# Paired scores and a new order in segment attention, and the expert layer's first group prepared within the first cross-attention, in a two-layer decoder on one core

## The chip, the cores and the metric

One core of a Trainium2 chip runs the whole decoder as one program. The metric is the device time of an execution in microseconds (us); of several runs the median counts.

## What is computed

A decoder of two pre-norm layers on x of 8 sequences x 256 tokens x 128 features, float32. Cut to what matters here:

```python
x = x + segment_attention(layernorm(x))   # 16 heads of 64, segments of 64 tokens, 16 memory keys
x = x + cross_attention0(layernorm(x), ctx)
x = x + experts(layernorm(x))             # 8 experts 128 -> 512 -> 128, exact GELU, top 2 of a softmax
x = x + causal_self_attention(layernorm(x))
x = x + cross_attention1(layernorm(x), ctx)
x = x + ternary_ffn(layernorm(x))

# segment attention, per segment and head: RMS norm, q and k rotated
k = concat(memory_k, k)                   # 80 keys for 64 queries
p = softmax(where(mask, q @ k.T / 8, NEG_INF))
out = (p @ concat(memory_v, v)) @ W_out

# experts
w, idx = top_k(softmax(x @ Wg + bg), 2)
y = sum over the two: w * (gelu(x @ W1[e] + b1[e]) @ W2[e] + b2[e])
```

## The kernel before

The stages run one behind the other: preparation, `segment_attention` (L408), the first cross-attention (`attention_stream`, L822, with the one layer cross0), `expert_layer` (L1517), then self-attention and the second cross-attention in one stream, the ternary layer, and the store of x. The tokens lie on the 128 partitions, x stays in on-chip memory, and each engine runs its own list of instructions in program order. A product that has to be exact is made of three products of float32 parts, high x high, high x low and low x high (`product`).

**Segment attention.** One step is one batch (256 tokens, two tiles of 128, four segments); there are eight. The step of batch s does its attention and, ahead of it, batch s+1's projections and the layernorm of batch s+2. A batch has 8 units of attention (`units`: a half of the heads g, a tile t, a row half par) of 4 heads for 128 queries. The order is written by hand in the list `body`, which every engine walks through with its own `do`:

- `scores` is on TensorE one product that writes the mask into a PSUM bank (L773) and 8 score products of 64 x 64 x 80 on top of it (L778); VectorE takes the maximum (L701), ScalarE the exponentials with their sums (L620, four of them, each with a read of the sum).
- `norm` is VectorE's reciprocal (L706) and multiplication (L708); `probsT` four transposes on TensorE (L787) and ScalarE's copy of them (L625).
- `chunk` is a projection of q or k by three products (L761), which VectorE turns into a product with a table and a shuffle (L697, L698), and POOL into two more operations (L565, L570). `v` is three wider products (L753) and ScalarE's copies (L613).
- `pv` is the product with v for two units (L804), `heads` ScalarE's copy of it (L629), `out` the output projection of a tile (L814) and its addition to x (L713). `ln` and `xn` are the layernorm ahead (L661 to L674), `xT` its transposes (L741) and their split (L604, L688).

In slot u of the step stand `scores` of unit u+2, a chunk, `norm` of u+1, `probsT` of u, another chunk. PSUM has two banks for scores, two for probsT, two for the projections (`proj`), one for pv and one for the output (`y`).

**First cross-attention.** `attention_stream` plans a period of 8 slots per batch from fixed lists: exp, max, masks and pv by rule, and between them what `fill[0]` to `fill[7]` name for each slot. Small products (row sums, normalization, the output projection, v) take turns in one PSUM bank, `misc`: each of the uses in `USES` waits until the one before has been read out (`misc_free`).

**Expert layer.** Tokens go through in four groups of 512 (`GROUPS`), each through 8 experts in 4 chunks of 512 hidden units, so 32 slots S of a GELU per group. The weights are loaded in 16 pieces through 4 buffers `raw`, split by ScalarE (`high`) and POOL (`low`). Ahead of a group come layernorm, transposes, router, ranking and the split of the routing weights; they are the items STATS to ROUTE, which `fronts` places in the slots of the group before. For the first group they stand ahead of the loop and in its first slots (`FIRST`).

## Time and profile before

| | us |
|---|---|
| three timed runs | 1264.85, 1272.78, 1274.02 |
| their median | 1272.78 |
| the profiled execution | 1264.68 |
| its span, first to last instruction | 1262.8 |
| segment attention | 30.4 to 317.3 |
| first cross-attention | 318.2 to 529.8 |
| expert layer | 530.8 to 766.2 |
| self-attention and second cross-attention | 767.0 to 1139.6 |
| ternary layer | 1141.0 to 1256.5 |

Over the span TensorE is busy 978.9 us (78%), VectorE 791.7 (63%), ScalarE 681.3 (54%), POOL 412.0 (33%). These shares are means over stages with different limits, so the sections below go by stage. PE is TensorE, DVE VectorE, ACT ScalarE, POOL GpSimd; L with a number is a line of the kernel. A row in order of time has the start and the length in us, the engine, the line, the operation, its output and inputs, and in brackets how long the engine was idle before it and what ended that.

### The profile page before, as it was taken

The page shows a single profiled execution, that of the slowest core. Times are in us where ns is not written, and L with a number is a line of the kernel's source. Part 1 is how long each engine was busy: PE and PEld are TensorE (multiplying, and loading weights), DVE is VectorE, ACT ScalarE, POOL GpSimd, SP SyncE. Part 2 cuts the span into 40 slices and gives each one's busy share as a digit, 9 for nine tenths or more (in the row PEclk, how much of TensorE's full clock was granted, in tenths as well). Part 3 has the DMA queues.
Part 4 walks back from the last instruction along what each step waited for, and adds up shares of the span by engine and source line. Part 5 has one row for each costly group of instructions (what it writes and reads, how often), then busy time and mean ns, then how long its engine had stood idle before and what let it go on. Part 6 is the DMA issues. An engine that isn't in the chain of part 4 may idle for free. (4 is left out here: it accounts for less than half of the span.)

```text
span 1262.8 us, 24943 instructions
## 1 busy us (share of the span) xinstructions
PE 978.9 (78%) x9375; PEld 622.7 (49%) x9377; DVE 791.7 (63%) x2011; ACT 681.3 (54%) x1437; POOL 412.0 (33%) x515
## 2 busy tenths in 40 slices
PE   4599999998378889678999993368778678792783
PEld 3477787786233444356766772123334334441343
DVE  6677777773266677267777765345557567547666
ACT  3266666666225565578778783236555546461221
POOL 0587777776332220044212125021122223101000
PEclk9599999999679999889999996658979889895976
DMA  6300000000232130121000001633423242200001
GB/s 197 36 2 2 2 2 2 2 2 1 36 51 43 29 50 3 35 67 34 2 1 1 1 1 14 68 44 39 54 39 54 41 57 41 39 4 0 1 0 33
DMA packets 53040, 35.70 MB, mean 28 GB/s; under 512 B 12679, under 2 KB 49724, under 8 KB 52924
## 3 DMA queue, kind: packets, MB, share of 16 engines
q1 hardware_dynamic: 50812, 32.59, 15.6%
q8 instruction: 74, 1.21, 0.4%
q10 hardware_dynamic: 2112, 1.55, 0.4%
q14 instruction: 42, 0.34, 0.1%
HBM read 11.51 MB, written 1.05 MB: 10 GB/s over the span
## 5 line engine op out<-in xcount | busy, mean ns | idle before, releaser
L1301 DVE TENSOR_REDUCE self_peak<-self_scores 128x4 f32<-128x1024 f32 (+1 forms) x96 | 116.5, 1222 | 98.1 <-PE self_scores L1352 98.0
L1210 ACT ACTIVATE self_probs<-self_scores 128x1024 f32<-128x1024 f32 x96 | 98.2, 1023 | 98.2 <-PE self_scores L1352 96.6
L620 ACT ACTIVATE seg_probs<-seg_scores,seg_neg_peak 128x80 f32<-128x80 f32 x256 | 80.4, 327 | 75.1 <-DVE seg_neg_peak L701 74.3
L1789 DVE TENSOR_TENSOR moe_h_low<-moe_h,moe_h_high 128x512 fp32r<-128x512 f32 x128 | 86.9, 687 | 50.8 <-ACT moe_h_high L1696 50.3
L565 POOL TENSOR_TENSOR seg_swapped<-seg_swapped,table 128x256 f32<-128x256 f32 x128 | 100.6, 786 | 16.3 <-DVE seg_swapped L698 16.3
L1301 DVE TENSOR_REDUCE cross_peak<-cross_scores 128x4 f32<-128x1024 f32 x64 | 77.9, 1224 | 38.6 <-PE cross_scores L1352 37.6
L1687 ACT ACTIVATE moe_h<-moe_h,b 128x512 f32<-128x512 f32 x128 | 84.4, 659 | 23.3 <-PE moe_h L1843 19.3
L1210 ACT ACTIVATE cross_probs<-cross_scores 128x1024 f32<-128x1024 f32 x64 | 65.3, 1023 | 49.5 <-PE cross_scores L1352 49.3
L1657 POOL TENSOR_TENSOR moe_acc<-moe_scaled,moe_acc 128x512 f32<-128x512 f32 x28 | 36.2, 1293 | 130.8 <-DVE moe_scaled L1801 130.7
L1696 ACT ACTIVATE moe_h_high<-moe_h 128x512 fp32r<-128x512 f32 x128 | 76.7, 599 | 4.1
L1485 PE MATMUL self_pv<-self_probs,values 128*32 128x128 f32 (+1 forms) x1024 | 67.8, 364 | 1.1 <-ACT self_o_cols L1214 1.1
L1885 PE MATMUL moe_y<-moe_h_high,moe_w_high 128*128 128x512 f32 x128 | 56.0, 438 | 10.2 <-DVE moe_h_low L1789 10.1
L761 PE MATMUL seg_proj<-seg_xT_high,seg_w_high 128*128 128x256 f32 x128 | 51.0, 398 | 10.0 <-DVE seg_xT_low L688 5.6
L1444 PE MATMUL self_scores<-stack 51*128 51x128 bf16 (+1 forms) x512 | 40.8, 262 | 22.2 <-DMA stack<-self_peak_rows 22.0
L698 DVE STREAM_SHUFFLE seg_swapped<-seg_proj 128x256 f32<-128x256 f32 x128 | 56.5, 442 | 0.0
L697 DVE TENSOR_TENSOR seg_term<-seg_proj,table 128x256 f32<-128x256 f32 x128 | 53.0, 414 | 4.7 <-PE seg_proj L761 1.9
L1843 PE MATMUL moe_h<-moe_xT_high,moe_w_high 128*128 128x512 f32 x128 | 52.7, 412 | 3.1 <-DVE moe_xT_low L1735 1.7
L1412 PE MATMUL self_scores<-stack 48*128 48x256 bf16 (+1 forms) x512 | 42.2, 269 | 15.8 <-DVE stack L1289 12.1
L620 ACT ACTIVATION_READ_ACCUMULATOR seg_probs<-seg_scores,seg_neg_peak 128x1 f32 x256 | 52.2, 204 | 0.0
L1843 PE MATMUL moe_h<-moe_xT_high,moe_w_low 128*128 128x512 f32 x128 | 51.6, 403 | 0.0
L1843 PE MATMUL moe_h<-moe_xT_low,moe_w_high 128*128 128x512 f32 x128 | 51.0, 399 | 0.0
L1885 PE MATMUL moe_y<-moe_h_high,moe_w_low 128*128 128x512 f32 x128 | 50.8, 397 | 0.0
(411 smaller groups left out, 2716.1 us busy)
## 6 DMA issues: line engine op xcount, KB each, us to landing
stack<-cross_part SPq DMA_DIRECT2D x96, 64.0 KB
self_raw<-self_part SPq DMA_DIRECT2D x96, 64.0 KB
stack<-self_part SPq DMA_DIRECT2D x96, 64.0 KB
moe_raw<-in_L_ffn_W SPq DMA_DIRECT2D x16, 256.0 KB, 2.9
stack<-in_L_attn_W_qkv SPq DMA_DIRECT2D x6, 256.0 KB, 4.8
self_v_raw<-self_vT SPq DMA_DIRECT2D x16, 64.0 KB
out<-x SPq DMA_DIRECT2D x1, 1024.0 KB, 5.1
self_y_raw<-self_oT_own SPq DMA_DIRECT2D x32, 24.0 KB
```

Source lines behind the costliest of these rows:

```text
L565: pool.tensor_tensor(swapped[:, r, :], swapped[:, r, :], chip["seg_sin"], ALU.mult).then_inc(sin_ready, 1)
L620: ins = act.activation(probs[:, r, i, :], scores[n % 2][:, A_KEYS * i:A_KEYS * i + A_KEYS], ACT.Exp, bias=neg_peak[:, r, i:i + 1], accum_o ...
L697: dve.tensor_tensor(term[:, r, :], heads, chip["seg_cos"], ALU.mult)
L698: dve.stream_shuffle(swapped[:, r, :], heads, [i ^ 1 for i in range(32)]).then_inc(proj_free[bank], 1)
L1210: act.activation(probs[:, u % RING, :], pairs[pair_of["exp", g, n]][:], ACT.Exp, scale=w["scale"])\
L1301: dve.reduce_max(to, heads, AX.X).then_inc(max_free, 1)
L1485: ins = mm(pv[32 * i:32 * i + 32, c + q0:c + 256], values[:, g % 2, k2, h, :], src, start=(k2 == 0 and (c == 0 or not causal)), stop=(k2 = ...
L1687: act.activation(h_ps[S % RING][:], h_ps[S % RING][:], ACT.Gelu, bias=chip["b1"][:, S % SLOTS:S % SLOTS + 1])\
L1696: act.activation(h_part[0][:, S % RING, :], h_ps[S % RING][:], ACT.Copy).then_inc(h_high, 1)
L1789: dve.tensor_tensor(h_part[1][:, S % RING, :], h_ps[S % RING][:], h_part[0][:, S % RING, :], ALU.subtract)\
L1843: ins = mm(h_ps[S % RING][:], w_part[i][:, n, 128 * c:128 * c + 128], xT_part[j][:, q % 2, :], start=(k == 0), stop=(k == 2))
L1885: ins = mm(y_ps[E % 2][:], w_part[i][:, 2 * (E % EXPERTS) + 1, 128 * c:128 * c + 128], h_part[j][:, S % RING, :], start=(c == 0 and k == 0 ...
```

## The change

Two parts, in one edit.

Segment attention: the scores of two units that differ only in the row half `par` become one step `pair` of four mask products of 64 x 64 and 16 score products, in which the two row halves and the two column halves of the array alternate. Scores get four PSUM banks instead of two; probsT has one instead of two, and `out` takes turns with chunks, v and xT in the two `proj` banks. The list of a step is written anew:

```diff
-    body, at = [("ln", 2, 0)], 0
+    body = [("ln", 2, 0)]
     for u in range(NU):
-        mine, at = products[at:at + in_slot[u]], at + in_slot[u]
+        body.append(("probsT", 0, u))
+        if u % 2 == 0:
+            body.append(("pair", 0, u + 2) if u + 2 < NU else ("pair", 1, u + 2 - NU))
         body.append(("scores", 0, u + 2) if u + 2 < NU else ("scores", 1, u + 2 - NU))
         if u in (3, 5, 7):
             body.append(("heads", 0, (u - 3) // 2))
-        body += mine[:1]
+        if u < NU - 1:
+            body.append(("chunk", 1, 2 * u))
         body.append(("norm", 0, u + 1) if u + 1 < NU else ("norm", 1, 0))
-        body.append(("probsT", 0, u))
-        body += mine[1:]
         if u == 1:
             body.append(("xn", 2, 0))
+        if u < NU - 1:
+            body.append(("chunk", 1, 2 * u + 1))
+        if u % 2:
+            body.append(("v", 1, u // 2))
         if u in (2, 4, 6):
             body.append(("pv", 0, u // 2 - 1))
-    body += [products[at], products[at + 1], ("pv", 0, 3), ("out", 0, 0), ("heads", 0, 3)] + products[at + 2:] + [("out", 0, 1), ("xT", 2, 0)]
+    body += [("pv", 0, 3), ("chunk", 1, NCH - 2), ("out", 0, 0), ("heads", 0, 3), ("chunk", 1, NCH - 1), ("out", 0, 1), ("xT", 2, 0)]
...
-                        mm(bank[:, 0:4 * A_KEYS], ident_b[:], chip["seg_mask_b"][:].rearrange("p i k -> p (i k)"),
-                           start=True, stop=False)
+                        for sg in range(2):
+                            for par in range(2):
+                                rows = slice(64 * par, 64 * par + 64)
+                                mm(banks[par][64 * sg:64 * sg + 64, 0:4 * A_KEYS], ident_b[rows, rows], mask[rows, :],
+                                   start=True, stop=False)
                         for i in range(4):
                             for sg in range(2):
-                                seg = 2 * t + sg
-                                ins = mm(bank[64 * sg:64 * sg + 64, A_KEYS * i:A_KEYS * i + A_KEYS],
...
+                                for par in range(2):
+                                    seg, r = 2 * t + sg, 64 * par
+                                    ins = mm(banks[par][64 * sg:64 * sg + 64, A_KEYS * i:A_KEYS * i + A_KEYS],
...
-                        ins.then_inc(scores_full, 1)
+                        ins.then_inc(scores_full, 2)
```

TensorE's list, in the middle of a step. Before, rows of a chunk (`seg_proj`), the transposes (`seg_pT`), a chunk, the scores of one unit, a chunk and the next transposes:

```order
L761 MATMUL seg_proj<-seg_xT_high,seg_w_high 128x256
L761 MATMUL seg_proj<-seg_xT_low,seg_w_high 128x256
L761 MATMUL seg_proj<-seg_xT_high,seg_w_low 128x256
L773 MATMUL seg_scores<-seg_mask_b,ident_b 128x320
L778 MATMUL seg_scores<-seg_k,seg_q 64x80 x8
L761 MATMUL seg_proj<-seg_xT_high,seg_w_high 128x256
L761 MATMUL seg_proj<-seg_xT_low,seg_w_high 128x256
L761 MATMUL seg_proj<-seg_xT_high,seg_w_low 128x256
L787 MATMUL seg_pT<-table,seg_probs 80x128 x4
```

And of the change:

```order
L758 MATMUL seg_proj<-seg_w_low,seg_xT_high 128x512
L797 MATMUL seg_pT<-table,seg_probs 80x128 x4
L782 MATMUL seg_scores<-seg_mask_b,ident_b 64x320 x4
L788 MATMUL seg_scores<-seg_k,seg_q 64x80 x16
L766 MATMUL seg_proj<-seg_xT_high,seg_w_high 128x256
L766 MATMUL seg_proj<-seg_xT_low,seg_w_high 128x256
L766 MATMUL seg_proj<-seg_xT_high,seg_w_low 128x256
```

The transposes moved to the head of the slot, ahead of the scores and of both chunks, and the scores of two units stand in one place.

First cross-attention and expert layer: the first group's layernorm, transposes, router, ranking and routing, the transposed output bias b2T, the table `pick`, the loads of the first 8 weight pieces and the split of the first four are taken out of `expert_layer` and become steps m_* in the fill lists of the first cross-attention, each for chosen batches (`EXPERT`). In the expert layer the weights' highs move one slot earlier (S % 4 in 0, 1 instead of 1, 2), and the first expert's routing row is spread in slot 3 like the others', not in slot 6.

```diff
+        fill[0] += [("m_load", 0), ("m_stats", 0), ("m_split", 0)]
+        fill[1] += [("m_b2", 0), ("m_route", 0)]
+        fill[2] += [("m_xn", 0), ("m_weight", 0)]
+        fill[3] += [("m_xT", 0)]
+        fill[5] += [("m_logits", 0), ("m_next", 0)]
+        fill[6] += [("m_probs", 0)]
+        fill[7] += [("m_rank", 0)]
...
+    EXPERT = {"m_load": (1,), "m_b2": (2,), "m_weight": (2, 3, 4, 5), "m_next": (6,), "m_stats": (4,), "m_xn": (4,), "m_xT": (4,),
+              "m_logits": (4,), "m_probs": (4,), "m_rank": (4,), "m_split": (5,), "m_route": (5,)}
+    USES = ("rows", "norm0", "norm1", "v", "v_rows", "oT", "y", "m_b2", "m_xT", "m_logits", "m_route")
...
+                    if what == "m_b2":
+                        nc.tensor.transpose(misc[:, 0:EXPERTS], chip["b2"][:], ident[0:EXPERTS, 0:EXPERTS]).then_inc(misc_full, 1)
+                    elif what == "m_xT":
+                        pe.wait_ge(m_ready["xn"], 1)
+                        for t in range(GT):
+                            ins = nc.tensor.transpose(misc[:, 128 * t:128 * t + 128], moe["xn"][:, t, :], ident)
+                        ins.then_inc(misc_full, 1)
...
-                nc.tensor.transpose(route_wide[:, 0:EXPERTS], chip["b2"][:], ident[0:EXPERTS, 0:EXPERTS]).then_inc(b2_full, 1)
-                front(XT, 0)
-                up(0)
-                front(LOGITS, 0)
-                for S in range(1, AHEAD):
+                for S in range(AHEAD):
                     up(S)
```

TensorE's list in the cross-attention of batch 4, after the change: the output projection of an earlier batch and the added transposes, and, some rows later, the row sums and the first of the eight router products, with what follows them:

```order
L1649 MATMUL cross_misc<-cross_w_out,cross_oT 128x128 x2
L1496 MATMUL cross_misc<-table,moe_xn 128x128 x4
L1593 MATMUL cross_scores<-stack 128x256 x4
...
L1641 MATMUL cross_misc<-table,cross_o_cols 128x128 x4
L1502 MATMUL cross_misc<-moe_router_part,moe_xT_high 128x16
L1502 MATMUL cross_misc<-moe_router_part,moe_xT_low 128x16
```

Both added products stand right behind another use of the same bank. The head of the expert layer, before and then of the change:

```order
L1857 MATMUL moe_route_wide<-table,b 128x8
L1820 MATMUL moe_out<-table,moe_xn 128x128 x4
L1843 MATMUL moe_h<-moe_xT_high,moe_w_high 128x512
L1843 MATMUL moe_h<-moe_xT_low,moe_w_high 128x512
L1843 MATMUL moe_h<-moe_xT_high,moe_w_low 128x512
L1828 MATMUL moe_out<-moe_router_part,moe_xT_high 128x16
```

```order
L1649 MATMUL cross_misc<-cross_w_out,cross_oT 128x128 x2
L1087 UNCONDITIONAL_BRANCH
L1948 UNCONDITIONAL_BRANCH
L1981 MATMUL moe_h<-moe_xT_high,moe_w_first_high 128x512
L1981 MATMUL moe_h<-moe_xT_low,moe_w_first_high 128x512
```

The bias, the transposes and the router products are gone from there; the first product of the layer is that of the first expert.

## Rows read from the trace of the kernel before

**Rows 1.** Stretches: length, busy PE, PEld, DVE, ACT, POOL, PEclk, DMA share, GB/s
```profile
134.46:166.32 31.86, 30.77 (x392) 25.27 (x391) 23.22 (x82) 21.72 (x86) 25.06 (x33) 1.00 0.01 2
...
428.71:450.40 21.69, 19.12 (x222) 8.80 (x222) 15.20 (x35) 12.72 (x18) 5.57 (x8) 1.00 0.25 39
530.80:545.60 14.80, 9.54 (x28) 7.69 (x29) 5.61 (x27) 10.26 (x15) 6.14 (x5) 0.50 0.44 114
603.80:657.50 53.70, 51.52 (x221) 37.80 (x220) 41.20 (x81) 42.64 (x69) 10.62 (x10) 1.00 0.00 1
```

**Rows 2.** Order of time, TensorE, a unit of scores and the chunk behind it
```profile
171.50 0.31 PE L773 MATMUL seg_scores<-seg_mask_b,ident_b 128*128 128x320 bf16 x1
...
172.45 0.39 PE L761 MATMUL seg_proj<-seg_xT_high,seg_w_high 128*128 128x256 f32 x1
```

**Rows 3.** Order of time, TensorE, masks of the first cross-attention
```profile
402.86 0.40 PE L1352 MATMUL cross_scores<-mask_k_swapped,ident_b 64*64 64x512 bf16 x2
...
403.10 0.38 PE L1352 MATMUL cross_scores<-mask_q_swapped,ident_b 64*64 64x512 bf16 x2
```

**Rows 4.** Order of time, TensorE and VectorE in segment attention
```profile
137.74 0.17 DVE L706 RECIPROCAL seg_inv_sum<-seg_sums 128x4 f32<-128x4 f32 x1
...
173.34 1.57 DVE L674 TENSOR_SCALAR seg_xn<-x,seg_mean_var,seg_rstd 128x128 f32<-128x128 f32 x2
...
263.40 0.36 PE L761 MATMUL seg_proj<-seg_xT_high,seg_w_high 128*128 128x256 f32 x1 [0.34 <-DVE seg_xT_low L688]
...
263.83 0.60 PE L787 MATMUL seg_pT<-table,seg_probs 128*80 128x128 f32 x4
264.19 0.37 PE L761 MATMUL seg_proj<-seg_xT_high,seg_w_high 128*128 128x256 f32 x1
...
264.11 0.42 DVE L697 TENSOR_TENSOR seg_term<-seg_proj,table 128x256 f32<-128x256 f32 x1 [0.45 <-PE seg_proj L761]
...
264.79 0.17 DVE L706 RECIPROCAL seg_inv_sum<-seg_sums 128x4 f32<-128x4 f32 x1
...
306.47 0.49 DVE L708 TENSOR_TENSOR seg_probs<-seg_probs,seg_inv_sum 128x320 f32<-128x320 f32 x1
...
307.11 0.61 PE L787 MATMUL seg_pT<-table,seg_probs 128*80 128x128 f32 x4 [0.73 <-DVE seg_probs L708]
```

**Rows 5.** Order of time, TensorE at a step's end, ScalarE in mid-step
```profile
160.17 1.15 PE L804 MATMUL seg_pv<-seg_probsT,stack 80*64 80x64 f32 x32
161.25 2.05 PE L814 MATMUL seg_y<-seg_w_out,seg_oT 128*128 128x128 f32 x16
...
163.06 0.48 PE L753 MATMUL seg_proj<-seg_w_high,seg_xT_high 128*128 128x512 f32 x1
...
185.89 0.33 ACT L620 ACTIVATE seg_probs<-seg_scores,seg_neg_peak 128x80 f32<-128x80 f32 x1 [0.52 <-DVE seg_neg_peak L701]
...
187.12 0.59 ACT L625 ACTIVATE seg_probsT<-seg_pT 80x512 f32<-80x512 f32 x1
```

**Rows 6.** Order of time, a use of the misc bank in the first cross-attention
```profile
430.83 0.66 PE L1492 MATMUL cross_misc<-table,cross_o_cols 128*128 128x128 f32 x4
...
432.40 0.35 DVE L1324 TENSOR_TENSOR cross_o<-cross_misc,cross_inv_sum 128x64 f32<-128x64 f32 x2
```

**Rows 7.** Groups by line, 530 to 556: count, busy us, mean ns, idle
```profile
L1751 DVE TENSOR_TENSOR moe_above<-moe_probs 128x256 f32<-128x256 f32 x1 | 1.5, 1530 | 0.0
...
L1820 PE MATMUL moe_out<-table,moe_xn 128*128 128x128 f32 x4 | 1.1, 435 | 3.6 <-DVE moe_xn L1731 3.6
```

**Rows 8.** Order of time, ScalarE, GELUs of the expert layer's first slots
```profile
539.07 0.66 ACT L1687 ACTIVATE moe_h<-moe_h,b 128x512 f32<-128x512 f32 x1 [1.23 <-PE moe_h L1843]
...
544.25 0.66 ACT L1687 ACTIVATE moe_h<-moe_h,b 128x512 f32<-128x512 f32 x1
...
550.02 0.66 ACT L1687 ACTIVATE moe_h<-moe_h,b 128x512 f32<-128x512 f32 x1
...
555.35 0.63 ACT L1687 ACTIVATE moe_h<-moe_h,b 128x512 f32<-128x512 f32 x1
```

More of the change, by code:

```diff
@@ L458, in segment_attention @@
     proj_uses = []
-    run(lambda what, n, s: proj_uses.append((what, n, s)) if what in ("chunk", "v", "xT") else None)
+    run(lambda what, n, s: proj_uses.append((what, n, s)) if what in ("chunk", "v", "xT", "out") else None)
     PROJ = {use: m for m, use in enumerate(proj_uses)}
@@ L710, in do @@
                     elif what == "out":
-                        dve.wait_ge(y_full, s * GT + n + 1)
+                        bank, times = proj_filled(what, n, s)
+                        dve.wait_ge(proj_full[bank], times)
                         row = x[:, s * GT + n, :]
-                        dve.tensor_tensor(row, row, y[:, 0:D], ALU.add).then_inc(y_free, 1)
+                        dve.tensor_tensor(row, row, proj[bank][:, 0:D], ALU.add).then_inc(proj_free[bank], 1)
                 run(do)
@@ L763, in do @@
                         ins.then_inc(proj_full[bank], 1)
-                    elif what == "scores":
-                        g, t, par = units[n]
-                        bank, r = scores[n % 2], 64 * par
+                    elif what == "pair":
+                        g, t, _ = units[n]
+                        banks = [scores[(n + par) % 4] for par in range(2)]
                         pe.wait_ge(term_used, s * NCH + (g + 1) * NCH // 2)
@@ L900, in skipped @@
             return True
+        if what in EXPERT:
+            return g not in EXPERT[what]
         if what in ONLY_OWN:
@@ L998, in attention_stream @@
             yT = sb("yT", [128, Y_GROUP, SEQ])
+        if not causal:
+            moe = chip["moe"]
+            m_ready = {k: sem("m_" + k) for k in ("stats", "rstd", "xn", "high", "low", "logits", "exp", "parts", "router", "small",
+                                                  "w_high", "w_low", "chain")}
+            tok01 = x[:, 0:GT, :]
         pairs = [pb(f"scores{i}", [128, 1024]) for i in range(3)]
@@ L1085, in do @@
                                 sp.dma_start(to[at:at + 8, rows], src).then_inc(stack_in[b], 16)
+                    elif what == "m_load":
+                        for i in range(RAW):
+                            load_expert(sp, chip, i)
+                    elif what == "m_next":
+                        for i in range(RAW):
+                            sp.wait_ge(m_ready["w_low"], i + 1)
+                            load_expert(sp, chip, RAW + i)
                     elif what == "v_spread":
@@ L1239, in _, with link @@
             def _(dve):
+                chain = [0]
+                def link(ins):
+                    chain[0] += 1
+                    ins.then_inc(m_ready["chain"], 1)
+                    dve.wait_ge(m_ready["chain"], chain[0])
                 def do(what, n, g):
@@ L1514, in attention_stream, with expert_tensors, sb, load_expert @@
         release(nc, sems)
+GROUP = 512
+GT = GROUP // 128
+RAW = 4
+PARTS = 3
+def expert_tensors(nc, ctx, chip):
+    def sb(name, shape, dt=F32):
+        return ctx.enter_context(nc.sbuf_tensor("moe_" + name, shape, dt))
+    m = chip["moe"] = {}
+    m["w_first"] = [sb(f"w_first_{p}", [128, 4, HID], F32R) for p in ("high", "low")]
+    m["raw"] = sb("raw", [128, RAW, HID])
+    m["xT_part"] = [sb(f"xT_{p}", [128, 2, GROUP], F32R) for p in ("high", "low")]
+    m["route"] = sb("route", [PARTS * EXPERTS, 2, GROUP], BF16)
+    m["pick"] = sb("pick", [PARTS * EXPERTS, EXPERTS, 128], BF16)
+    m["pick_small"] = sb("pick_small", [PARTS * EXPERTS, EXPERTS])
+    m["b2T"] = sb("b2T", [128, EXPERTS])
+    m["router_part"] = sb("router_part", [128, 2 * EXPERTS], F32R)
+    for name, shape in (("stats", [6]), ("mean_var", [2]), ("var_eps", []), ("rstd", []), ("xn", [D]), ("logits", [EXPERTS]),
+                        ("peak", [1]), ("probs", [EXPERTS]), ("total", [1]), ("above", [EXPERTS, EXPERTS]),
+                        ("same", [EXPERTS, EXPERTS]), ("rank", [EXPERTS]), ("weight", [EXPERTS])):
+        m[name] = sb(name, [128, GT] + shape)
+    m["parts"] = sb("parts", [128, GT, PARTS, EXPERTS], BF16)
+    m["raw_in"] = [nc.alloc_semaphore(f"moe_raw_in{i}") for i in range(RAW)]
+def load_expert(sp, chip, n):
+    a, m = chip["a"], chip["moe"]
+    e, r = n // 2, n % RAW
+    if n % 2 == 0:
+        sp.dma_start(m["raw"][:, r, :], a["L0_ffn_W1"][e]).then_inc(m["raw_in"][r], 16)
+    else:
+        sp.dma_start(m["raw"][:, r, :].rearrange("p (c d) -> p c d", c=CHUNKS),
+                     a["L0_ffn_W2"][e].rearrange("(c p) d -> p c d", p=128)).then_inc(m["raw_in"][r], 16)
 def expert_layer(nc, chip):
-    a = chip["a"]
-    GROUP = 512
-    GT = GROUP // 128
     GROUPS = TILES // GT
@@ L1596, in expert_layer @@
         route_ps = out_ps[:, 0:GROUP // 2].bitcast(BF16)[0:PARTS * EXPERTS]
[L1598 removed]
+        sems.extend(raw_in)
         w_high, w_low = sem("w_high"), sem("w_low")
```

303 lines of the change are left out of this document (174 added, 129 removed).

## The prediction

> **What bounds the kernel now.** Read first the table by stage, then inside a stage the engine rows in order of time. In the segment stage [rows 1] a batch takes 31.86 us and TensorE is busy 30.77 of them, POOL 25.06, VectorE 23.22, ScalarE 21.72: TensorE sets the pace and little else waits. Six of the eight batches are such periods. In the first cross-attention a batch takes 21.69 us with TensorE busy 19.12, VectorE 15.20, ScalarE 12.72: TensorE again, but with 2.6 us of small waits. At the front of the expert layer (530.80 to 545.60) nothing is full: TensorE is busy 9.54 of 14.80 us, at a granted clock of 0.50, that is 1.2 GHz, because it waits for statistics, transposes and weights one after the other. A steady expert group (603.80 to 657.50) takes 53.70 us for 32 slots, 1.68 us each [rows 1]. So the change works on three different limits, and I price them apart.
>
> **Segment, the pair.** Before, one unit of scores costs TensorE 172.45 - 171.50 = 0.95 us from the mask to the next chunk [rows 2], and there are eight in a batch. The pair does two units in one go, with the two row halves and the two column halves of the array at once. That four 64x64 quarters do run side by side is seen for bf16 in the cross masks: four products are under way from 402.86, and the next four start at 403.10, 0.24 us later for 512 columns [rows 3]. For the fp32 score products no row shows it. From below a pair costs one unit, 0.95; from above two, 1.90. I take 0.95, the nearest row being the masks. That takes 4 x 0.95 = 3.8 us of TensorE's work from a batch: 30.77 becomes 27.0.
>
> A rule of the Trainium skill speaks against taking the 3.8 us as won: in "TensorEngine Tiling (Array Packing)", Performance Considerations, PSUM Bottleneck, packing speeds TensorE up but not the emptying of PSUM, which may then set the pace. The trace agrees that VectorE, ScalarE and POOL keep their 23.22, 21.72 and 25.06 us. By that rule alone a period could still fall to POOL's 25.06; the sum below goes another way, by the chain of waits.
>
> **Segment, the new order.** What decides is the chain that the new list makes. In a slot u TensorE now stands at probsT(u) first, which waits for norm(u) on VectorE; behind it stand the pair (even slots) and chunk 2u; VectorE has chunk 2u's two operations ahead of norm(u+1); and probsT(u+1) waits for that. Before, norm(u+1) came on TensorE's list ahead of probsT(u) with no such ring, and VectorE could run one chunk behind. Round the ring, by [rows 4]: transposes to next chunk 264.19 - 263.83 = 0.36; chunk start to VectorE's first operation 264.11 - 263.40 = 0.71; that to the reciprocal 264.79 - 264.11 = 0.68; the reciprocal 0.17; multiplication's start to the transposes' start 307.11 - 306.47 = 0.64. Sum 2.56 in an odd slot; in an even slot the pair stands in it, 3.51. TensorE's own work in a slot is less (odd: 0.36, two chunks of 0.43, a v product), so the ring is what counts. VectorE's other work, one maximum and the second chunk's two operations, fits beside it, except xn in slot 1: 1.57 us in the steady state [rows 4]; the next even slot has room for about half, so + 0.8.
>
> Slots 1 to 6 give 3 x 2.56 + 3 x 3.51 = 18.2. The ring begins when norm(1) does: before, 137.74 - 134.46 = 3.28 after the step's start [rows 1, 4], which I keep. So norm(7) begins at 3.28 + 18.2 + 0.8 = 22.3. Behind it, by [rows 4, 5]: norm and hop 0.17 + 0.64; transposes 0.36; then ScalarE, whose list has the copy of probsT (0.59), the four exponentials of the last scores (187.12 - 185.89 = 1.23) and only then the heads copy (about 0.6), for which pv 3 waits; pv 161.25 - 160.17 = 1.08; two chunks at 0.43; two output products at 163.06 - 161.25 = 1.81; and four hops of about 0.15. Sum 9.75. A period is 32.0 against 31.86: the 3.8 us that TensorE is spared come back as its waiting. Six periods: + 0.9; the prologue's pair, - 0.9. **Segment: nothing.** Ends: - 27 (seven steps at 28, see rival A) and + 26 (rival B).
>
> **First cross-attention, what it takes in.** Four of the added steps (b2, xT, logits, route) need the one misc bank of PSUM right behind another use of it, so TensorE stands until VectorE has emptied it. A use like that holds the bank from 430.83 to 432.40 + 0.35 = 432.75 [rows 6]; less the 0.4 of its own products, 1.5 us: 4 x 1.5 = 6.0. TensorE's own new work: the transposes (1.1 us at the half clock [rows 7], so 0.55), eight small router products and the route transposes, taken as about 1.5 more: together 2. VectorE gets some 8 us within the one batch g = 4 (the comparison alone 1.53 [rows 7]) against 21.69 - 15.20 = 6.5 free there; ScalarE and POOL have room in every batch for one weight piece each, and the four 256 KB weight loads go to SP's queue ahead of the stack copies of the same batch, where the transfers have the cover of a batch. I take 6 + 2 = **+ 8**; below, + 2, if the waits fall into the 2.6 us that TensorE idles anyway; above, + 16, if all of VectorE's 8 us come on top.
>
> **Expert layer, what it loses.** The first GELU starts at 539.07, 8.3 us after the layer begins; with everything at hand it needs only three products at the half clock and a hop, 1.6 us: 6.7 gained. The second follows at 544.25, 5.2 later instead of 1.7, since two table loads and an Exp stand between: 3.5. Slot 5 to slot 6, 550.02 to 555.35, is the wait for the routing: 5.3 instead of 1.7, 3.6 [rows 8]. Some 2.5 more goes in the slots up to the steady 1.68. Sum 16.3. Against it: the clock is at 0.50 in this stretch [rows 1], and dense products now stand right in it. A slot's six products take 1.26 us at 2.4 GHz and 2.5 at 1.2 GHz, so some four slots lose about 0.85 each: - 3.4. **- 13**, from - 8 (the clock stays low to 546, or the later weights come late) to - 16.
>
> **Sum.** 0 + 8 - 13 = - 5 on the profiled execution's 1264.68 us: 1259.7. The three timed runs lie 0.2 to 9.3 us above that execution and their median, 1272.78, 8.1 above; I add half of it, 4: **1264 us**. One per cent of the median, 12.7 us, is about what a measurement of this kernel tells from no change.
>
> **The rivals.** *A, the ring is covered and TensorE (27.0) or POOL (25.06) stays the bound.* For: the rows of the ring are taken where engines were idle, and VectorE may overlap more than I allow. Against: each link of it is a wait in program order. A period of 28 gives 7 x - 3.9 = - 27: 1237. *B, slower: the fp32 score products of the two row halves do not run side by side.* Place: the pair in every even slot, which is in the ring; price up to 0.95 for each of 28 pairs behind the first: + 26, 1290; at half of it + 13, 1277. It decides as soon as a pair takes over 1.4 us. For: no fp32 row with four quarters; against: the masks. *C, the cross-attention pays more than the expert layer gains* (+ 16 against - 8): + 8, 1276. For: one bank for seven kinds of use; against: the room in VectorE's other batches. *D, the clock falls in the segment.* The new step is busy 27.0 of 32.0, 84%; the cross-attention at 88% is granted 1.00, the expert front at 64% is granted 0.50 [rows 1]. One step at 1.2 GHz would cost some 54 - 32 = 22 us: 1286. "TensorE: Matmul & The Clock Gate" of the Trainium skill, Part 1, says that activity is what releases the throttle; by that rule the added waiting could bring it back, and the row at 88% says that little idling does not.
>
> **How the numbers follow.** My forecast (1252 to 1276) has 0.45, A 0.25, B 0.15, C 0.10, D 0.05. Below 1260 lie A and a quarter of the forecast: faster 0.36. Above 1285.5 lie some three quarters of B (0.11), D (0.04) and a fifth of C (0.02): slower 0.17. Between: 0.47. The range for 8 in 10 runs from A's 1237 to D's 1286.
>
> **What would show it.** Right: in the segment steps TensorE's busy time falls to about 27 in a period of about 32, with idle time ahead of L797 put down to VectorE's probabilities (seg_probs); a pair of 0.95 from L782 to the chunk; cross-attention batches of 21.7 except two or three that are 2 to 5 longer; the first GELU 1.6 us after the layer's start and no gap of 5. Wrong: segment periods of 28 to 29 (A), a pair of 1.4 or more (B), or a granted clock under 1.00 in the steps (D).

## The result: slower by 1.9 per cent

The changed kernel takes 1293.05 us (median of four runs, 1284.46 to 1298.63) against 1271.49 us of the kernel before (four runs, 1264.85 to 1274.02): a ratio of 1.0194, 95% interval 1.015 to 1.0238. The prediction, 1264 us in a range of 1237 to 1286, missed.

The profiled execution of the change took 1298.63 us, the longest of its four; it is 33.95 us above the profiled execution of before (1264.68), which is below all the timed runs of that kernel. The stages below so add up to more than the 21.6 us between the medians. From the ends of the stages in the two traces:

| stage | before | change | difference | forecast |
|---|---|---|---|---|
| up to the end of segment attention | 317.28 | 346.27 | + 29.0 | 0 |
| first cross-attention (to its last addition to x) | 212.1 | 224.8 | + 12.7 | + 8 |
| expert layer (to the first work of the next stage) | 237.8 | 227.6 | - 10.2 | - 13 |
| the rest of the span | 495.7 | 497.9 | + 2.2 | 0 |

So the two terms on the second part had the right sign and were 3 to 5 us off; the loss is in segment attention. Its steps in the table of stretches, after (length, busy PE, PEld, DVE, ACT, POOL, granted clock, DMA):

```profile
69.61:107.99 38.38, 30.46 (x399) 25.89 (x399) 25.25 (x81) 23.10 (x87) 24.78 (x33) 0.87 0.01 2
107.99:144.97 36.98, 29.12 (x400) 25.07 (x399) 24.91 (x82) 22.11 (x85) 25.29 (x33) 0.91 0.01 2
144.97:180.61 35.64, 27.66 (x400) 23.53 (x399) 24.90 (x82) 22.12 (x85) 25.62 (x34) 0.95 0.01 2
180.61:214.70 34.09, 26.12 (x400) 22.04 (x399) 24.91 (x82) 22.12 (x85) 25.43 (x34) 1.00 0.01 2
214.70:247.54 32.84, 26.12 (x400) 22.10 (x399) 23.43 (x82) 22.10 (x85) 25.93 (x34) 1.00 0.01 2
247.54:281.63 34.09, 26.12 (x400) 22.04 (x399) 24.92 (x82) 22.12 (x85) 25.43 (x34) 1.00 0.01 2
281.63:314.00 32.37, 24.64 (x366) 20.36 (x365) 22.31 (x68) 22.13 (x85) 22.10 (x29) 0.89 0.01 2
314.00:346.30 32.30, 25.70 (x336) 22.50 (x334) 9.82 (x30) 14.21 (x60) 16.93 (x8) 0.79 0.01 2
```

Two things are to be seen. Where the clock is 1.00, TensorE's work did fall, from 30.77 [rows 1] to 26.12, and the step still grew from 31.86 to 33.67 in the mean: 1.8 us, some 11 over six steps. And the clock is not 1.00 in the first three steps, which take 8.7 us more than 34.09 each would, nor in the last two, which together take 64.6 instead of 55.4: 9.2 more (the last two rows cut this stretch in halves). In the first three steps TensorE's busy time is 8.9 us above 3 x 26.12, which is about as much as these steps are longer: the slower clock lengthens the same work.

An even slot of the ring in the change, in order of time, TensorE first:

```profile
194.84 0.60 PE L797 MATMUL seg_pT<-table,seg_probs 128*80 128x128 f32 x4
195.37 0.33 PE L782 MATMUL seg_scores<-seg_mask_b,ident_b 64*64 64x320 bf16 x4
195.53 0.72 PE L788 MATMUL seg_scores<-seg_k,seg_q 64*64 64x80 f32 x32
196.19 0.38 PE L766 MATMUL seg_proj<-seg_xT_high,seg_w_high 128*128 128x256 f32 x1
...
199.00 0.61 PE L797 MATMUL seg_pT<-table,seg_probs 128*80 128x128 f32 x4 [0.78 <-DVE seg_probs L712]
```

and VectorE's and POOL's share of it:

```profile
196.90 0.42 DVE L701 TENSOR_TENSOR seg_term<-seg_proj,table 128x256 f32<-128x256 f32 x1
...
197.59 0.16 DVE L710 RECIPROCAL seg_inv_sum<-seg_sums 128x4 f32<-128x4 f32 x1
197.78 0.73 POOL L569 TENSOR_TENSOR seg_swapped<-seg_swapped,table 128x256 f32<-128x256 f32 x1 [0.23 <-DVE seg_swapped L702]
197.79 1.06 DVE L712 TENSOR_TENSOR seg_probs<-seg_probs,seg_inv_sum 128x320 f32<-128x320 f32 x1
```

The ring runs as it was written down: transposes, pair, chunk, VectorE's operations, reciprocal, multiplication, the next transposes, which TensorE waits for. From 194.84 to 199.00 it takes 4.16 us where 3.51 was forecast. The pair is faster than thought, 196.19 - 195.37 = 0.82; the four fp32 quarters do run side by side. But from the transposes to the pair's mask there pass 0.53 us, not the 0.36 to a chunk [rows 4], and the multiplication takes 1.06 us, not 0.49 [rows 4].

The traces tell when the multiplication is long. POOL's rotation operation (L569) starts 0.01 us ahead of it, and the multiplication ends 0.35 us after that operation has ended. Of the 64 multiplications of the change, 20 start while no rotation operation of POOL runs, and each takes 0.49 us; of the other 44, all but one end about 0.35 us after the operation in flight, or take 0.49 if that is longer, and 20 so take 1.05 to 1.07. In the trace of before two do. The new list brings this about: the chunk's shuffle (L702), which releases POOL, now stands directly ahead of the reciprocal and the multiplication. The step of 32.84 us in the table shows the price: its eight multiplications take 4.5 us together, and 6.0 in the steps of 34.09.

In the cross-attention, three of the four added uses of the misc bank, TensorE:

```profile
504.21 0.66 PE L1496 MATMUL cross_misc<-table,moe_xn 128*128 128x128 f32 x4 [1.91 <-DVE x L1461]
...
511.76 0.28 PE L1502 MATMUL cross_misc<-moe_router_part,moe_xT_high 128*128 128x16 f32 x1 [1.32 <-DVE cross_o L1453]
...
523.37 0.39 PE L1508 MATMUL cross_misc<-ident_b,moe_parts 128*24 128x128 bf16 x4 [1.81 <-DVE cross_o L1453]
```

1.91, 1.32 and 1.81 us of idle TensorE, put down to VectorE's reading of the use before, and 1.32 at the fourth (452.38): the 1.5 of the prediction. And the front of the expert layer, ScalarE:

```profile
574.23 0.66 ACT L1842 ACTIVATE moe_h<-moe_h,b 128x512 f32<-128x512 f32 x1 [0.41 <-PE moe_h L1981]
...
575.94 0.65 ACT L1842 ACTIVATE moe_h<-moe_h,b 128x512 f32<-128x512 f32 x1
```

The first GELU starts 1.65 us after the layer's first product (572.58) and the second 1.7 later; before, the first came 8.3 us after the layer's start and the second 5.2 later [rows 8].

### The profile page after: what moved, and what is told of

Read it like the earlier page. It is cut to its first block and busy times, and to the rows that moved or that the text cites. A ratio compares the mean times of both kernels' runs of the same rounds, so it can differ in the third digit from the quotient of the medians.

```text
span 1296.6 us, 24998 instructions
## 1 busy us (share of the span) xinstructions
PE 973.4 (75%) x9441; PEld 619.8 (48%) x9441; DVE 802.3 (62%) x2011; ACT 682.1 (53%) x1435; POOL 415.3 (32%) x515
## 3 DMA queue, kind: packets, MB, share of 16 engines
q8 instruction: 74, 1.21, 0.4%
q10 hardware_dynamic: 2112, 1.55, 0.4%
HBM read 11.51 MB, written 1.05 MB: 10 GB/s over the span
## 5 line engine op out<-in xcount | busy, mean ns | idle before, releaser
L569 POOL TENSOR_TENSOR seg_swapped<-seg_swapped,table 128x256 f32<-128x256 f32 x128 | 99.9, 781 | 57.8 <-DVE seg_swapped L702 57.3
L624 ACT ACTIVATE seg_probs<-seg_scores,seg_neg_peak 128x80 f32<-128x80 f32 x256 | 79.7, 323 | 27.4 <-DVE seg_neg_peak L705 26.5
L797 PE MATMUL seg_pT<-table,seg_probs 128*80 128x128 f32 x256 | 39.4, 277 | 30.5 <-DVE seg_probs L712 29.8
L629 ACT ACTIVATE seg_probsT<-seg_pT 80x512 f32<-80x512 f32 x64 | 38.1, 595 | 45.6 <-PE seg_pT L797 45.0
L702 DVE STREAM_SHUFFLE seg_swapped<-seg_proj 128x256 f32<-128x256 f32 x128 | 56.5, 441 | 0.0
L766 PE MATMUL seg_proj<-seg_xT_high,seg_w_high 128*128 128x256 f32 x128 | 47.5, 371 | 9.6 <-DVE seg_swapped L702 6.2
L574 POOL TENSOR_TENSOR seg_k<-seg_term,seg_swapped 128x256 f32<-128x256 f32 x64 | 50.2, 784 | 5.0
L574 POOL TENSOR_TENSOR seg_q<-seg_term,seg_swapped 128x256 f32<-128x256 f32 x64 | 49.6, 774 | 5.0
L2017 PE MATMUL moe_y<-moe_h_high,moe_w_high 128*128 128x512 f32 x96 | 42.4, 441 | 8.3 <-DVE moe_h_low L1928 8.0
```

The lines of the kernel that those rows point to most:

```text
L569: pool.tensor_tensor(swapped[:, r, :], swapped[:, r, :], chip["seg_sin"], ALU.mult).then_inc(sin_ready, 1)
L574: pool.tensor_tensor(dst, term[:, r, :].rearrange("p (s t) -> p s t", t=SEG), swapped[:, r, :].rearrange("p (s t) -> p s t", t=SEG), ALU.a ...
L624: ins = act.activation(probs[:, r, i, :], scores[n % 4][:, A_KEYS * i:A_KEYS * i + A_KEYS], ACT.Exp, bias=neg_peak[:, r, i:i + 1], accum_o ...
L702: dve.stream_shuffle(swapped[:, r, :], heads, [i ^ 1 for i in range(32)]).then_inc(proj_free[bank], 1)
L766: ins = mm(proj[bank][:, 0:SEQ], w_part[i][:, at:at + 128], xT_part[j][:, b, :], start=(k_ == 0), stop=(k_ == 2))
```

## The experiments

The theory from the trace of the change: the ring (probsT at the head of the slot) sets the step; the waiting in it lets the granted clock fall. Rivals: the smaller number of PSUM banks; the pair itself; VectorE; an action of one part on the other. Ratios are against the kernel before on the same chip. Steps are compared at a clock of 1.00, from one profile each.

**The two parts apart.** `e1_segment_only`: `segment_attention` of the change in the kernel before.

> The kernel before with the changed segment attention alone. If the segment stage is where the time goes (the trace of the change: its end at 346.3 instead of 317.3), this run is about 29 us slower than before, 1300, slower than the whole change by some 5. Rival, that the first cross-attention's 12.7 us more follow from what the segment left behind (clock): then its cross-attention is longer here too, at least 5 us over the 212 of before.

Measured: 1290.2 us, ratio 1.0178 (1.0093 to 1.0263). Segment attention ends at 339.24, 22.0 later than before in its own profile; the cross-attention takes its old time (551.59 - 339.24 = 212.35 to the last addition). The segment stage is where the time goes, and it doesn't slow the stage behind it. That it ends 7 us earlier here than in the change, with the same code, goes with the clock: two steps at 0.95 and four at 1.00, which take 34.1 each; so the run is 10 us under the 1300 expected. The segment code of before varies too: in two other profiles it ends at 321.49 (`e2_experts_only`) and 320.28 (`e8_free_misc_slots`), with 0.83 and 0.88 in its last stretch.

`e2_experts_only`: `segment_attention` of before in the change.

> The change without its segment attention: the order and scores of before, the expert front inside the first cross-attention. If the two parts do not act on each other: cross-attention + 12.7, experts - 10.3, so + 2 us, within 0.5 per cent of before. Rival, that the cross-attention's loss follows from the slower segment: then it is shorter than before by 5 to 10 us.

Measured: 1269.56 us, ratio 0.999 (0.9952 to 1.0028); cross-attention 224.3, 12.2 more than before. No action of one part on the other shows, and the second is worth nothing as it stands: what the expert layer gains the cross-attention pays.

**The ring and what stands behind it.** `e3_pair_old_order`: the pair in the order of before.

```diff
-        body.append(("probsT", 0, u))
...
-        if u < NU - 1:
-            body.append(("chunk", 1, 2 * u))
+        body.append(products[2 * u])
         body.append(("norm", 0, u + 1) if u + 1 < NU else ("norm", 1, 0))
+        body.append(("probsT", 0, u))
+        body.append(products[2 * u + 1])
...
-        if u % 2:
-            body.append(("v", 1, u // 2))
...
-    body += [("pv", 0, 3), ("chunk", 1, NCH - 2), ("out", 0, 0), ("heads", 0, 3), ("chunk", 1, NCH - 1), ("out", 0, 1), ("xT", 2, 0)]
+    body += [products[NCH], products[NCH + 1], ("pv", 0, 3), ("out", 0, 0), ("heads", 0, 3)] + products[NCH + 2:] + [("out", 0, 1), ("xT", 2, 0)]
```

> The change with the pair kept and the order of before around it (norm of u+1 ahead of probsT of u on every list; PSUM banks as in the change). Theory ring (probsT at the head of the slot closes a ring TensorE - VectorE - TensorE): the ring is gone, segment steps at 29 to 31 us with TensorE at 26, clock 1.00; total 1250 to 1265. Rival banks (one probsT bank, output products in the projection banks cost the time): steps stay at 33 or more. Rival pair (the pair itself is slow): likewise.

Measured: 1265.25 us, ratio 0.9975 (0.9938 to 1.0012), steps of 32.04 at clock 1.00. Without the ring the loss is gone; but the 29 to 31 us did not come, though TensorE is busy only 27.4 us. The table of stretches, the slots of a step and its end apart, says why. Before:

```profile
134.46:157.30 22.84, 22.36 (x315) 18.30 (x314) 21.05 (x74) 14.71 (x70) 19.07 (x25) 1.00 0.01 3
157.30:166.32 9.02, 8.41 (x80) 6.98 (x79) 2.17 (x9) 7.01 (x18) 5.99 (x9) 1.00 0.00 0
```

and with the pair in the old order:

```profile
135.09:157.80 22.71, 19.13 (x324) 15.72 (x322) 21.51 (x77) 14.86 (x71) 18.95 (x25) 1.00 0.01 3
157.80:167.13 9.33, 8.26 (x77) 6.68 (x77) 1.57 (x6) 6.80 (x16) 6.20 (x9) 1.00 0.01 2
```

In the slots VectorE is busy 21.05 of 22.84 us before; at the step's end, behind the last chunk, it is busy 2.17 of 9.02. The mean over the step, 23.22 of 31.86 [rows 1], hides that. TensorE and VectorE are both nearly full in the slots; TensorE's work fell by 3.2 us there and the slots by 0.13. The single probsT bank makes TensorE wait 1.6 us a step there for ScalarE's copy; with VectorE busy 21.51 of 22.71 at most 1.2 us could have come of that.

`e10_before_xn_at_the_end`: the kernel before with xn (VectorE) moved out of slot 1, to behind pv 3.

> The kernel before with xn alone moved to the step's end. The prediction read the steps of before as TensorE's: then nothing changes (31.8 to 31.9 a step). Theory, that in the slots VectorE (21.05 of 22.84 us) and TensorE (22.36) are both full: 0.3 to 0.6 less a step, as TensorE has no more to give, total 0 to 4 less. Rival VectorE alone: 1.3 to 1.6 less a step, total 8 to 10 less.

Measured: 1268.32 us, ratio 0.9987 (0.9957 to 1.0016): no difference that the runs show. The steps are 31.13 in the profile, 0.7 less than 31.86; six of them make 4 us, which the interval holds. A load taken from VectorE alone shortens a step that the prediction had read as TensorE's, by a little more than expected.

`e6_probsT_later`: the change with only probsT moved back; v products and the two late chunks stay.

```diff
-        body.append(("probsT", 0, u))
...
         body.append(("norm", 0, u + 1) if u + 1 < NU else ("norm", 1, 0))
+        body.append(("probsT", 0, u))
```

> The change with one line moved: probsT of u behind norm of u+1, where it stood before. v products stay in the odd slots and two chunks at the step's end, pair and PSUM banks as in the change. Theory ring plus VectorE: the ring is gone, and VectorE, which fills the slots, has two chunks less in them than in the old order (14 instead of 16): steps of 30 to 31 us, total 1250 to 1258. Rival VectorE alone sets it and the ring cost nothing: 33 to 34 as in the change. Rival banks: 32 or more.

Measured: 1274.8 us, ratio 1.0053 (1.0024 to 1.0083), steps of 32.17 at clock 1.00. The ring is worth 33.67 - 32.17 = 1.5 us a step, but 30 to 31 was too low: a miss, as VectorE still has xn in the slots (the next run shows it). The 32.17 alone would also have suited the rival of the banks; the next run keeps the banks and falls below it. Over the whole stage this one line counts for far more than 1.5 us a step: segment attention ends at 322.14, 24.1 us earlier than in the change's profile and 4.9 later than in that of before. Three steps were still at 0.95, but the last two took 54.4 instead of 64.6.

`e7_xn_at_the_end`: that, and xn at the step's end.

```diff
-        if u == 1:
-            body.append(("xn", 2, 0))
...
-    body += [("pv", 0, 3), ("chunk", 1, NCH - 2), ("out", 0, 0), ...
+    body += [("pv", 0, 3), ("chunk", 1, NCH - 2), ("xn", 2, 0), ("out", 0, 0), ...
```

> As the run with probsT later, and xn (1.4 to 1.6 us of VectorE in the slots, 0.7 where POOL is idle) moved from slot 1 to the end of the step, where VectorE waits. Theory VectorE: steps 1.0 to 1.5 us shorter than there, 29 to 29.5; total about 8 to 10 us less. Rival TensorE or ScalarE is the bound by then: less than 0.5 us a step.

Measured: 1263.73 us, ratio 0.9967 (0.9944 to 0.999); steps of 30.57, 1.6 less, the whole run 11 less. VectorE it was, though 29 to 29.5 was missed, as the run before stood at 32.17. Its gain is not xn alone: the eight multiplications take 4.0 us a step here and 5.2 there. A step:

```profile
167.20:190.50 23.30, 20.98 (x330) 16.86 (x328) 19.74 (x73) 18.47 (x79) 20.08 (x26) 1.00 0.01 2
190.50:197.77 7.27, 5.71 (x70) 5.50 (x71) 2.77 (x9) 2.97 (x8) 5.37 (x9) 1.00 0.01 2
```

`e9_change_xn_at_the_end`: the change with xn moved by the same edit, the ring kept.

> The change with xn alone moved from slot 1 to the step's end; probsT stays at the head of the slot. Theory: the ring costs time by itself, beside VectorE's load: steps at clock 1.00 of 32.0 to 32.6 (33.7 less 1.1 to 1.7), so 1.5 to 2 above the run with probsT later and xn at the end (30.57); total 1275 to 1282. Rival, that xn in the ring was all of the loss: 30.6 as there, total about 1264.

Measured: 1289.23 us, ratio 1.0164 (1.0108 to 1.022): above the expected range. Its steps are 34.09, but at a clock of 0.95:

```profile
176.43:210.52 34.09, 27.63 (x401) 23.62 (x400) 23.25 (x82) 22.03 (x85) 25.72 (x34) 0.95 0.01 2
```

A step at 0.95 is 1.55 longer than one at 1.00 in the change (35.64 against 34.09); less that, these would be about 32.5, an estimate. By that the ring costs 1.5 to 2 us a step by itself, with xn or without. In this profile the clock fell in all six steps; in the change, which has the ring too, in three. That xn was all of the loss is refuted: 25 us lie between this run and `e7_xn_at_the_end`, which differs from it in the place of probsT alone.

`e5_pair_behind_chunk`: the change with the pair, and with it the maximum and exponentials, moved.

```diff
+        if u < NU - 1:
+            body.append(("chunk", 1, 2 * u))
         if u % 2 == 0:
             body.append(("pair", 0, u + 2) if u + 2 < NU else ("pair", 1, u + 2 - NU))
+        body.append(("norm", 0, u + 1) if u + 1 < NU else ("norm", 1, 0))
         body.append(("scores", 0, u + 2) if u + 2 < NU else ("scores", 1, u + 2 - NU))
...
-        if u < NU - 1:
-            body.append(("chunk", 1, 2 * u))
-        body.append(("norm", 0, u + 1) if u + 1 < NU else ("norm", 1, 0))
```

> The change with the pair one place later in even slots, behind chunk 2u, and the maximum and exponentials behind norm. Theory ring: the pair (0.98 us in the ring with its tile change) leaves the ring of the even slots, which falls from 4.16 to about 3.2; four even slots a step, so steps of about 30 us at clock 1.00, total 20 to 25 below the change, about 1268. Rival VectorE (it is busy 21.4 of 25.3 us in the slots already): even slots fall by 0.3 to 0.5 only, steps of 32 to 33.

Measured: 1319.02 us, ratio 1.041 (1.0362 to 1.0459): 50 us off, the worst of all. Two things had been moved at once. On VectorE the maximum now stands behind norm; by the lists ScalarE's exponentials then come late, the copies of v behind them too, and with them a projection bank, for which TensorE's chunk waits:

```profile
165.51 0.39 PE L766 MATMUL seg_proj<-seg_xT_high,seg_w_high 128*128 128x256 f32 x1 [0.80 <-ACT seg_v L617]
...
168.23 0.42 DVE L701 TENSOR_TENSOR seg_term<-seg_proj,table 128x256 f32<-128x256 f32 x1 [1.21 <-PE seg_proj L766]
```

That reads as a second ring, through ScalarE and the two banks; it was not switched off by a run. TensorE's wait ahead of the last pv product grew as well, to 2.8 us from 1.7, and all six steps were below 1.00 (0.88 to 0.96). What the pair's place alone costs, this run doesn't tell.

`e12_unpaired`: the run with xn at the end, but unit by unit as before, in the same four banks.

```diff
-                    elif what == "pair":
-                        g, t, _ = units[n]
-                        banks = [scores[(n + par) % 4] for par in range(2)]
+                    elif what == "scores":
+                        g, t, par = units[n]
+                        bank, r = scores[n % 4], 64 * par
...
-                        ins.then_inc(scores_full, 2)
+                        ins.then_inc(scores_full, 1)
```

> The run with probsT later and xn at the end, but with the scores unit by unit as before (one mask product of 128 x 128, eight score products), in the same four banks and the same order. Theory: with VectorE relieved TensorE's 3.5 us count: its work is 30.3 us a step, steps of 31.3 to 31.8 instead of 30.57, total 5 to 8 more. Rival: the pair is worth nothing, as VectorE and the chain at the step's end set the time: steps of 30.6 to 30.9.

Measured: 1290.13 us, ratio 1.0154 (1.0097 to 1.0212); steps of 33.34 at clock 1.00 against 30.57. In this order the pair is worth 2.8 us a step and, by the two ratios, 24 us in all, more than expected. Not all of that is TensorE's work: unpaired, the eight multiplications take 5.5 us a step instead of 4.0, and four of the six steps were below 1.00. Nor is this the best order without the pair: `e10_before_xn_at_the_end` has steps of 31.13, so that pair and new order together gain 0.56 us a step on it. In the order of before the pair was worth nothing (32.04 against 31.86).

**The clock.** `e4_kept_busy`: the change with five extra products ahead of each odd chunk.

```diff
+                            for _ in range(5 if n % 2 else 0):
+                                mm(proj[bank][:, 0:SEQ], w_part[0][:, at:at + 128], xT_part[0][:, b, :], start=True, stop=True)
                             for k_, (i, j) in enumerate(product):
```

> The change with five extra products ahead of every second chunk in segment attention (the chunk's first product repeated and overwritten; results the same): some 0.6 us more work for TensorE per slot, in time in which it only waits. Theory clock (the waiting lets the granted clock fall in steps 1 to 3 and in the last two): clock 1.00 in all steps, steps of 33 to 35 us, the segment 10 to 18 us shorter than in the change although work was added, total 1275 to 1285. Rival, that the ring alone sets the time and the clock follows from something else: no gain, or 4 to 8 us longer.

Measured: 1301.28 us, ratio 1.0265 (1.0185 to 1.0344): no gain. Its profile shows steps like these at 1.00, and the last one before the end:

```profile
139.31:173.66 34.35, 30.45 (x440) 26.53 (x439) 24.95 (x82) 22.09 (x85) 25.44 (x34) 1.00 0.01 2
...
242.33:278.27 35.94, 32.02 (x441) 28.11 (x440) 24.95 (x82) 22.08 (x85) 25.44 (x34) 0.95 0.01 2
```

Five of six steps were granted 1.00, and the segment ended 3.9 us earlier than in the change's profile, but 3.1 later than with the segment part alone, where four of six were at 1.00 with no filling. As a cure it failed. It does show that TensorE only waited: 30.43 instead of 26.12 us of work a step, and the steps at 1.00 grew by 0.25 us alone.

The traces show where the clock falls. This wait stands in a step of the change that kept 1.00, and in one that did not:

```profile
208.89 1.15 PE L814 MATMUL seg_pv<-seg_probsT,seg_v 80*64 80x64 f32 x32 [1.69 <-ACT seg_oT L633]
...
173.23 1.44 PE L814 MATMUL seg_pv<-seg_probsT,stack 80*64 80x64 f32 x32 [1.70 <-ACT seg_oT L633]
```

It is TensorE's wait at the step's end, ahead of the last pv product, for ScalarE's copy of the heads. In the second case the granted clock is 1.00 from 165 to 173.5 and 0.50, that is 1.2 GHz, from 174 to 177. In the profile with xn moved in the change (`e9_change_xn_at_the_end`) the last five of the six steps fall right behind this same wait (1.68 to 1.70 us), in the runs with probsT later and without the pair most falls come next to the wait of 1.5 to 1.75 us in the same place. The ring's own waits are shorter, 0.8. So it is rather this wait than the ring that the fall follows, and the added products, which stand ahead of the chunks, left it as it was (1.69 us at 270.60, behind which that profile's one step fell). In the four profiles that have segment attention with unpaired scores and the step's end of before, TensorE has no such wait, and the first six steps of each stayed at 1.00. With the pair in the old order, two of the six steps fell in the slots, next to waits of 0.5 to 0.7 us only, so this wait is not all of it. That it is the cause of the others was not tried.

**The misc bank.** `e8_free_misc_slots`: segment attention of before, and the four uses in the slots that have no use of their own.

```diff
-        fill[1] += [("m_b2", 0), ("m_route", 0)]
-        fill[3] += [("m_xT", 0)]
-        fill[5] += [("m_logits", 0), ("m_next", 0)]
-        fill[6] += [("m_probs", 0)]
-        fill[7] += [("m_rank", 0)]
+        fill[1] += [("m_rank", 0)]
+        fill[5] += [("m_next", 0)]
+        fill[6] += [("m_b2", 0), ("m_xT", 0), ("m_route", 0)]
+        fill[7] += [("m_logits", 0)]
```

(with m_probs in slot 0, m_split in slot 2, and m_probs and m_rank a batch later).

> The segment attention of before with the expert front inside the first cross-attention, its four uses of the misc bank moved to slots 6 and 7 of the period, which have no use of their own (probs, rank, split, route one batch later). Theory waits (1.3 to 1.9 us of TensorE at each of four uses): the cross-attention takes 218 to 220 us instead of 224.3 (run with the expert front alone), total 4 to 6 us less than there. Rival VectorE (8 us in one batch): it stays within 1.5 us of 224.

Measured: 1256.25 us, ratio 0.9919 (0.9885 to 0.9952), 13 less than the expert front alone, or 9 by the two ratios, which are from different chips; the cross-attention takes 536.05 - 320.28 = 215.8 us to its last addition, 8.5 less, more than expected. The batch that held three of the uses, with the expert front alone:

```profile
478.45:504.08 25.63, 21.07 (x248) 9.81 (x252) 16.89 (x41) 12.02 (x17) 1.27 (x1) 0.93 0.08 11
```

and with the uses moved (two of the three; the third stands in the next batch, 17.23 us against 17.42):

```profile
474.28:494.64 20.36, 18.83 (x240) 9.02 (x234) 17.15 (x42) 12.71 (x17) 1.27 (x1) 1.00 0.10 14
```

The waits fall to 0.31 us at most, and the clock is at 1.00 again. VectorE's work in that batch is the same and does not hold it up.

**Both mended.** `e11_both_mended`: pair, probsT later, xn at the end, and the misc uses moved.

> Pair, probsT later, xn at the step's end, and the misc uses in slots 6 and 7. If the two parts add up: segment steps of 30.6, cross-attention of 215 to 217 us, total 8 to 10 below the run with xn at the end (1263.7) and so 1252 to 1256, under the kernel before by 0.9 to 1.3 per cent. Rival, that the clock takes one of them back: 1257 to 1262.

Measured: 1251.56 us, ratio 0.9859 (0.9814 to 0.9903), faster than the kernel before by 1.4 per cent and than the change by about 3. The time is just below the expected range, the ratio a little better. Steps of 30.6 at clock 1.00 and a cross-attention of 216.3, as expected; three of six steps were still below 1.00:

```profile
101.90:135.81 33.91, 30.00 (x400) 25.30 (x399) 22.92 (x82) 21.41 (x85) 25.29 (x33) 0.90 0.01 2
...
198.51:229.10 30.59, 26.70 (x400) 22.36 (x399) 22.51 (x82) 21.41 (x85) 25.47 (x34) 1.00 0.01 2
```

## Why the prediction was wrong

- **What bounds the kernel now: half right.** "TensorE sets the pace and little else waits" came from the mean over a step. In the slots VectorE was nearly as full. The pair in the old order shows it: 3.4 us of TensorE's work gone, nothing gained.
- **The pair: the size was off, in its favour.** 0.82 us instead of 0.95, TensorE 26.12 us a step instead of 27.0. Rival B is refuted.
- **The ring: the mechanism was right, its size too small.** 4.16 us in an even slot instead of 3.51. The term that fails is the multiplication with its hop (the time until the next engine starts): 199.00 - 197.79 = 1.21 instead of 0.64, which is 0.57 of the 0.65. The hop to the pair, 0.53 instead of 0.36, and the shorter pair nearly cancel. Odd slots came out at 2.72 (2.56 forecast), norm(7) at 23.9 after the step's start (22.3), the end at 34.09 (32.0) or 32.84. The start, 3.27 us (3.28), was right. The 0.49 in the multiplication's term was taken from a row [rows 4] in which POOL was at no such work; the longer time was in the trace of before, directly behind the reciprocal that the same sum uses:

```profile
264.98 0.73 POOL L565 TENSOR_TENSOR seg_swapped<-seg_swapped,table 128x256 f32<-128x256 f32 x1 [5.85 <-DVE seg_swapped L698]
264.99 1.07 DVE L708 TENSOR_TENSOR seg_probs<-seg_probs,seg_inv_sum 128x320 f32<-128x320 f32 x1
```

- **"Segment: nothing": the step that failed.** Some 11 of its 29 us are the ring's undersized terms. The other 18 stand in steps with a clock below 1.00, three early ones and the last two, on which the forecast had nothing at all: rival D had one step in it and a chance of 0.05. Its 22 us come near the 18 by luck: no step ran at 1.2 GHz throughout, five of eight ran partly at it. The argument against D was that the cross-attention keeps 1.00 at 88% busy; a step of the change at 1.00 is 77% busy (26.12 of 34.09), not 84%, since the ring was longer. The busy share alone does not tell, though: without the pair TensorE is 91% busy (30.30 of 33.34), and four of six steps fell. The sum had the wait for the heads copy, behind which the clock falls, as a term of the step's end, but gave it no price in clock. Moving probsT back took 24.1 of the 29 us away, most of the part with the clock among them.
- **The Trainium skill's rules.** "TensorEngine Tiling (Array Packing)", Performance Considerations, PSUM Bottleneck, held better than the sum: VectorE, which does much of the emptying, was a limit in the slots. I had weighed it against whole-step means and so left it out. "TensorE: Matmul & The Clock Gate", Part 1, says that activity releases the throttle; the steps of the change agree with it in direction (three of six at 0.87 to 0.95, where before all six were at 1.00), and so does the run with added products (one of six), without a gain in time.
- **Cross-attention, + 8: right in mechanism, low in size.** + 12.7. The four waits of 1.9, 1.3, 1.8 and 1.3 us, 6.4 in all, are the 6.0 of the sum; what was missing is that two batches then ran at 0.92 and 0.93. One batch took 8.3 us more (25.68 against 17.43), where two or three by 2 to 5 were forecast. Moving the uses to free slots took away 8.5 us, so VectorE's 8 us, the upper end, cost at most the other 4.
- **Experts, - 13: - 10.2.** The front went as said, 6.5 us of the 6.7. The first group went from 64.7 to 59.7 us from its first GELU, 5.0 where the terms left 6.2, and the third group took 1.4 more, at a granted clock of 0.97.

Still open: what decides which steps are granted less. The same segment code had two steps below 1.00 in one profile and three in another, the filled one another pattern, and the wait that the falls follow stands in every step. With probsT later most of that part of the loss was gone, but no run changed the wait or the clock alone.

## What to carry to other kernels

Read an engine's load in the stretch in which it works, not over the period: an engine at 73% of a step may be full for two thirds of it, and then relieving its neighbour gains nothing until its work is spread over the rest. Follow an order written by hand as a ring through all engines: an instruction that waits for another engine belongs behind what that engine needs from this one. Take an operation's length from a row in which the neighbouring engines do what they will do in the new order. And ask of a shared bank which slots have no use of it; the same added work cost 12 us in one place and about 4 in another.

## What the runs showed of the hardware

- Four fp32 products of 64 x 64, in the four quarters, run side by side: the 16 of a pair (32 records in the trace) start within 0.66 us (195.53 to 196.19), where the 8 of a unit (16 records), in two quarters, took 0.70 (171.75 to 172.45 before).
- A VectorE multiplication of 128 x 320 that starts while a POOL operation of 128 x 256 runs ends about 0.35 us after that one (1.06 us at 197.79, POOL from 197.78 for 0.73); one that starts first takes 0.49 (227.59), and POOL's operation, started at 227.66, then takes 1.02. Whichever starts first delays the other. So it is in 895 of the 896 multiplications of the 14 profiles; no run moved POOL's work to try it.
- Steps at a mean granted clock of 0.95 are about 1.6 us longer than the same steps at 1.00 (35.64 against 34.09; 33.77 against 32.17 in the run with probsT later).
- The granted clock fell behind waits of TensorE as short as 1.5 to 1.75 us (1.70 at 173.23 in the change, then 0.50), and did not fall behind the same wait in other steps (1.69 at 208.89).
